# Laying out anew the jobs that take row maxima in a causal attention

### What is the reference?

```python
q, k_self, v_self = (qkv[:, :, 0], qkv[:, :, 1], qkv[:, :, 2])
k = jnp.concatenate([k_self, k_ctx], axis=1)
v = jnp.concatenate([v_self, v_ctx], axis=1)
scores = jnp.einsum('bthd,bshd->bhts', q, k) * scale
mask = (j >= t) | (j <= i)
scores = jnp.where(mask, scores, -jnp.inf)
attn = jax.nn.softmax(scores, axis=-1)
attn_out = jnp.einsum('bhts,bshd->bthd', attn, v).reshape(b, t, d)
x = x + attn_out
...
```

### What was edited?

Two heads of the 64-row tile are written to partitions 0 to 63 and 64 to 127 of one bank and reduced together. Pieces of several heads that fit into 512 columns lie side by side in a bank and are reduced by one instruction. The last tile is cut at 512, 973 and 1,101 keys instead of 512, 845 and 1,101. Jobs are counted by group and no longer by head; a head's slot, the transposed maxima and the transfers to the query stack follow.

```diff
 def max_slot(h, i):
-    return QH * (FULL if i == 0 else (i - 1) % FULL) + h
+    return QH * (FULL if i == 0 else (i - 1) % FULL) + (h if i else h // 2)
+
+def max_base(h, i):
+    return 0 if i else WINDOW * (h % 2)
+
+def causal_pieces(end, rows):
+    cuts = [0] + [end - rows - (end - rows) % BANK] * (end - rows >= BANK) + [end]
+    if end > 2 * BANK:
+        cuts = [0, BANK, end - rows, end]
+    return list(zip(cuts, cuts[1:]))
...
-        cuts = list(range(0, end, BANK)) + [end]
-        if cuts[-1] - cuts[-2] < rows:
-            cuts[-2] = end - HALF
-        for piece, (c0, c1) in enumerate(zip(cuts, cuts[1:])):
-            mask = (0, c1 - c0 - rows, rows) if c1 == end else None
-            jobs.append((rows, 1, c1 - c0, i, piece, ((AT[i], 0, c0, c1 - c0, mask),)))
-    return jobs
+        pieces = causal_pieces(end, rows)
+        stacked = 1 if i else 2
+        for piece, (c0, c1) in enumerate(pieces):
+            m = c1 - c0
+            mask = lambda at: (0, at + m - rows, rows) if c1 == end else None
+            count = min(QH // stacked, BANK // m)
+            for at in range(0, QH, stacked * count):
+                heads = range(at, at + stacked * count)
+                parts = tuple(Part(h, max_base(h, i), rows, AT[i], m * n, c0, m, mask(m * n))
+                              for n in range(count) for h in heads[stacked * n:stacked * (n + 1)])
+                jobs.append((at + stacked * count, Job(parts, count, m, max_slot(at, i), 1, piece)))
+    return [job for _, job in sorted(jobs, key=lambda one: one[0])]
...
-FIRST_JOBS = 6
+FIRST_JOBS = 4
...
-    ring = lambda g, q: [("ring", g, q, h, j) for h in range(QH) for j in range(len(jobs_of(g)))]
+    ring = lambda g, q: [("ring", g, q, j) for j in range(len(jobs_of(g)))]
...
-    shift_dmas = lambda g, q: 0 if rows_of(g, q) else len(tiles_of(kinds * g))
+    shift_dmas = lambda g, q: 0 if rows_of(g, q) else len(tiles_of(kinds * g)) + (0 in tiles_of(kinds * g))
...
-                    ins = pe.matmul(bk[0:rows, c:c + m], qs[q][0:KR, h, query:query + rows],
+                    ins = pe.matmul(bk[base:base + rows, c:c + m], qs[q][0:KR, h, query:query + rows],
...
-                dst = nmx[0:rows, q % 2, slot:slot + QH * (n - 1) + 1:QH, piece]
-                src = bk[0:rows, 0:n * wd].rearrange("p (t n) -> p t n", t=n)
+                dst = nmx[:, q % 2, slot:slot + step * (n - 1) + 1:step, piece]
+                src = bk[:, 0:n * wd].rearrange("p (t n) -> p t n", t=n)
                 dve.tensor_reduce(dst, src, AX.X, ALU.max, negate=True).then_inc(ring.done["v"], 1)
...
-    order = tag(0, [("begin",)] + head + [("kept",)] + vals[:EARLY_VALS] + spread(ring0, vals[EARLY_VALS:], 4, 20))
+    order = tag(0, [("begin",)] + head + [("kept",)] + vals[:EARLY_VALS] + spread(ring0, vals[EARLY_VALS:], 3, 15))
```

More of the change, by code:

```diff
@@ L77 @@
 Step = namedtuple("Step", "func shots gives masks")
+Job = namedtuple("Job", "parts count width slot step piece")
+Part = namedtuple("Part", "h base rows query col key width cover")
 def max_slot(h, i):
-    return QH * (FULL if i == 0 else (i - 1) % FULL) + h
+    return QH * (FULL if i == 0 else (i - 1) % FULL) + (h if i else h // 2)
[6 more added lines that the diff above has]
+    return list(zip(cuts, cuts[1:]))
 def causal_ring_jobs(c):
@@ L102, in window_ring_jobs @@
     tiles = [i for i in CHUNKS[c] if i]
-    return [(P, FULL, w, tiles[0], 0,
-             tuple((AT[i] - WINDOW, w * n, S + AT[i] - WINDOW, w, (0, w * n, w)) for n, i in enumerate(tiles)))]
+    return [Job(tuple(Part(h, 0, P, AT[i] - WINDOW, w * n, S + AT[i] - WINDOW, w, (0, w * n, w))
+                      for n, i in enumerate(tiles)), FULL, w, max_slot(h, tiles[0]), QH, 0) for h in range(QH)]
 def causal_keys(blk):
@@ L171, in shift_tokens @@
         return [("shift", g, q)]
-    tiles = sorted({i for job in jobs_of(g) for i in range(job[3], job[3] + job[1])})
-    return [("row", g, q, i) for i in tiles]
-FIRST_JOBS = 6
+    return [("row", g, q, i) for i in CHUNKS[g] if i or jobs_of is causal_ring_jobs]
+FIRST_JOBS = 4
 def attention_tokens(jobs_of, steps_of, kinds, lag, lead, settle):
     groups = [(c, q) for c in range(len(CHUNKS)) for q in range(NQ)]
-    ring = lambda g, q: [("ring", g, q, h, j) for h in range(QH) for j in range(len(jobs_of(g)))]
+    ring = lambda g, q: [("ring", g, q, j) for j in range(len(jobs_of(g)))]
     steps = [(q, kinds * g + kind, s) for g in range(len(CHUNKS)) for kind in reversed(range(kinds)) for q in range(NQ)
@@ L760, in step @@
             elif what == "ring":
-                g_, q, h, j = args
+                g_, q, j = args
                 wait_stacked(g_, q)
-                rows = ring_jobs[g_][j][0]
-                for query, c, key, m, cover in ring_jobs[g_][j][5]:
+                for h, base, rows, query, c, key, m, cover in ring_jobs[g_][j].parts:
                     if cover:
                         m0, to, mn = cover
-                        pe.matmul(bk[0:rows, to:to + mn], identb[0:rows, 0:rows], mask[0:rows, m0:m0 + mn], start=True,
-                                  stop=False, skip_group_check=True)
-                    ins = pe.matmul(bk[0:rows, c:c + m], qs[q][0:KR, h, query:query + rows],
+                        pe.matmul(bk[base:base + rows, to:to + mn], identb[0:rows, 0:rows], mask[0:rows, m0:m0 + mn],
+                                  start=True, stop=False, skip_group_check=True)
+                    ins = pe.matmul(bk[base:base + rows, c:c + m], qs[q][0:KR, h, query:query + rows],
                                     ks[q][0:KR, h, key:key + m], start=cover is None, stop=True, skip_group_check=True)
@@ L779, in step @@
                 for h in range(QH):
-                    slot = max_slot(h, i)
-                    ins = pe.matmul(bk[KR:KR + 1, h * P:h * P + ROWS[i]], nmb[:, q % 2, slot:slot + 1], identb[:, 0:ROWS[i]],
+                    slot, base = max_slot(h, i), max_base(h, i)
+                    ins = pe.matmul(bk[KR:KR + 1, h * P:h * P + ROWS[i]], nmb[:, q % 2, slot:slot + 1],
+                                    identb[:, base:base + ROWS[i]],
                                     start=True, stop=True, skip_group_check=True)
@@ L859, in tensor @@
         return step, None
-    slots_of = lambda g_: FULL * QH + (QH if first and g_ == 0 else 0)
+    slots_of = lambda g_: FULL * QH + (QH // 2 if first and g_ == 0 else 0)
     def scalar(act):
@@ L887, in step @@
                     slot = max_slot(0, i)
-                    act.dma_start(qs[q][KR:KR + 1, :, q0:q0 + ROWS[i]],
-                                  nmT[slot:slot + QH, q % 2, 0:ROWS[i]]).then_inc(shift_loaded[q % 2], 16)
+                    if i:
+                        act.dma_start(qs[q][KR:KR + 1, :, q0:q0 + ROWS[i]],
+                                      nmT[slot:slot + QH, q % 2]).then_inc(shift_loaded[q % 2], 16)
+                    for b in range(0 if i else 2):
+                        act.dma_start(qs[q][KR:KR + 1, b::2, q0:q0 + ROWS[i]],
+                                      nmT[slot:slot + QH // 2, q % 2, WINDOW * b:WINDOW * (b + 1)])                           .then_inc(shift_loaded[q % 2], 16)
                     q0 += ROWS[i]
@@ L1071, in step @@
             elif what == "ring":
-                g_, q, h, j = args
-                rows, n, wd, i0, piece, _ = ring_jobs[g_][j]
-                slot = max_slot(h, i0)
-                dst = nmx[0:rows, q % 2, slot:slot + QH * (n - 1) + 1:QH, piece]
-                src = bk[0:rows, 0:n * wd].rearrange("p (t n) -> p t n", t=n)
+                g_, q, j = args
+                _, n, wd, slot, step, piece = ring_jobs[g_][j]
+                dst = nmx[:, q % 2, slot:slot + step * (n - 1) + 1:step, piece]
+                src = bk[:, 0:n * wd].rearrange("p (t n) -> p t n", t=n)
                 dve.tensor_reduce(dst, src, AX.X, ALU.max, negate=True).then_inc(ring.done["v"], 1)
-                if h == QH - 1 and j == len(ring_jobs[g_]) - 1:
+                if j == len(ring_jobs[g_]) - 1:
                     dve.wait_ge(*ring.emptied(token))
@@ L2449, in attention @@
                 t[n] = put_projection(f"{n}_{tag}", shape, dt)
-            slots, wide = (FULL * QH + QH, max(WIDTH)) if first else (FULL * QH, HALF)
+            slots, wide = (FULL * QH + QH // 2, max(WIDTH)) if first else (FULL * QH, HALF)
             for n, shape in (("probs", [P, t["nprobs"], 2, 2, wide]), ("oT", [P, 2, wide])):
```

### Where does the old version spend its time?

The page is one execution under the profiler, slowest core; times in us unless marked ns, Lnnn a source line. Parts: engine busy times, 40 slices in busy tenths (PEclk is TensorE's granted clock), DMA queues, the critical chain, the costliest instruction groups (busy, mean ns, idle before and its releaser), DMA issues.

```text
span 385.3 us, 7667 instructions; the slowest of 8 cores (383.6 to 385.3 us)
## 1 busy us (share of the span) xinstructions
PE 348.5 (90%) x2815; PEld 235.5 (61%) x2815; DVE 258.5 (67%) x638; ACT 195.2 (51%) x340; POOL 131.2 (34%) x265
## 2 busy tenths in 40 slices
PE   5997889989989989789799899999979997989995
PEld 2555434444444444349698675677756877878995
DVE  5566889879988898108765785675127685498841
ACT  1364035636774656876072449755525544245450
POOL 3144001020643264120331174828704203436450
PEclk9998899999999999999899999999999999999999
DMA  7469996750000000000001997951670000000000
GB/s 227 119 87 126 130 127 72 259 193 3 2 0 2 2 0 3 3 0 4 2 0 37 111 108 112 233 173 50 206 269 1 2 0 3 2 0 1 2 29 27
DMA packets 16458, 26.26 MB, mean 68 GB/s; under 512 B 2650, under 2 KB 11802, under 8 KB 15650
## 3 DMA queue, kind: packets, MB, share of 16 engines
q1 hardware_dynamic: 16246, 25.76, 33.8%
q10 hardware_dynamic: 176, 0.02, 0.0%
HBM read 16.49 MB, written 0.53 MB: 44 GB/s over the span
## 4 chain that ended last, share of the span: by engine, by line
PE 66%; DVE 18%; ACT 7%; issue 5%; POOL 2%; ACTq 0%; POOLq 0%; DVEq 0%
PE banks L829 10%; PE banks L805 8%; PE banks L769 7%; DVE nmx_causal L1077 6%; PE banks L245 5%; PE banks L742 4%; PE banks L1245 4%; PE banks L2221 3%; PE banks L310 3%; PE banks L767 3%; PE banks L759 2%; PE banks L854 2%; PE banks L1917 2%; PE banks L840 2%; PE banks L2266 2%
## 5 line engine op out<-in xcount | busy, mean ns | idle before, releaser
L1077 DVE TENSOR_REDUCE nmx_causal<-banks 64x1 f32<-64x512 f32 (+5 forms) x176 | 88.3, 548 | 9.8 <-PE banks L769 7.8
L953 ACT ACTIVATE probs_causal<-banks 128x640 f32<-128x640 f32 (+3 forms) x84 | 64.8, 798 | 38.3 <-PE banks L805 24.0
L769 PE MATMUL banks<-ks_causal,qs_causal 96*64 96x512 bf16 (+5 forms) x176 | 56.7, 338 | 2.5 <-DVE nmx_causal L1077 1.5
L805 PE MATMUL banks<-qs_causal,ks_causal 97*128 97x256 bf16 (+4 forms) x256 | 41.1, 270 | 2.9 <-ACT probs_causal L953 2.9
L676 POOL TENSOR_SCALAR_AFFINE_SELECT probs_causal<-probs_causal 128x512 f32<-128x512 f32 (+3 forms) x24 | 13.2, 551 | 80.0 <-ACT probs_causal L953 79.9
L829 PE MATMUL banks<-probs_causal,v_causal 128*17 128x256 f32 (+4 forms) x512 | 39.0, 377 | 1.4 <-ACT oT_causal L964 1.2
L805 PEld LDWEIGHTS banks<-qs_causal,ks_causal 97*128 97x128 bf16 (+1 forms) x256 | 22.5, 100 | 13.0 <-ACT probs_causal L953 6.1
L769 PEld LDWEIGHTS banks<-ks_causal,qs_causal 96*128 96x128 bf16 (+1 forms) x176 | 17.4, 100 | 20.6 <-DVE nmx_causal L1077 9.8
L676 POOL TENSOR_SCALAR_AFFINE_SELECT probs_window<-probs_window 128x512 f32<-128x512 f32 (+1 forms) x40 | 21.6, 547 | 16.7 <-ACT probs_window L953 15.0
L1077 DVE TENSOR_REDUCE nmx_window<-banks 128x2 f32<-128x384 f32 x32 | 17.4, 557 | 9.4 <-PE banks L769 9.2
L310 PE MATMUL banks<-identb 128*128 128x512 bf16 x63 | 16.9, 412 | 4.8 <-POOL near L629 4.3
(11 more groups left out here) (284 smaller groups left out, 738.6 us busy)
## 6 DMA issues: line engine op xcount, KB each, us to landing
ks_causal<-parts_causal SPq DMA_DIRECT2D x24, 137.6 KB
fs_weighted<-in_fside SPq DMA_DIRECT2D x4, 616.0 KB, 4.2
raw_ff<-in_L_xattn_w SPq DMA_DIRECT2D x2, 1024.0 KB, 8.0
qs_causal<-parts_causal SPq DMA_DIRECT2D x24, 72.0 KB
qs_window<-parts_window SPq DMA_DIRECT2D x24, 64.0 KB, 4.1
ks_window<-parts_window SPq DMA_DIRECT2D x12, 99.2 KB
xk_causal<-in_x_keys SPq DMA_DIRECT2D x2, 512.0 KB, 5.1
wk_folded<-in_L_xattn_wk SPq DMA_DIRECT2D x1, 1024.0 KB, 6.3
```

The source lines that it names most:

```text
L769: ins = pe.matmul(bk[0:rows, c:c + m], qs[q][0:KR, h, query:query + rows], ks[q][0:KR, h, key:key + m], start=cover is None, stop=True, sk ...
L805: ins = pe.matmul(banks[0:nk, at + side, o:o + n], ks[q][0:kr, 2 * pair + side, key:key + nk], qs[q][0:kr, 2 * pair + side, q0:q0 + n], st ...
L953: ins = act.activation(dst, src, ACT.Exp, scale=DH ** -0.5)
L1077: dve.tensor_reduce(dst, src, AX.X, ALU.max, negate=True).then_inc(ring.done["v"], 1)
```

### How long did it take before?

| what | before |
|---|---|
| time, median of 3 runs | 388.47 us (387.43 to 394.39) |
| profiled execution: time, span of the slowest core | 387.02 us, 385.3 us |
| busy: TensorE, VectorE, ScalarE, GpSimd | 348.5, 258.5, 195.2, 131.2 us |
| chain that ended last: TensorE, VectorE, ScalarE, issue | 66%, 18%, 7%, 5% |
| of it, the causal maxima's reductions and the ring matmuls | 6%, 7% |
| causal reductions: first and last start | 38.8 us, 151.3 us |

### What was predicted before the run?

In the causal stage VectorE's row maxima were taken to set most of the pace, TensorE's matmuls the rest. Of 10.7 us saved, 6.7 return on the path, less 1.7: net 5 us, so 383.5 us, between 379 and 388.

### Faster or slower?

Run time went up by 3.1%.

| | before | after |
|---|---|---|
| time, median | 388.47 us | 400.28 us (399.46 to 401.14, 4 runs) |
| ratio to before | | 1.031 (95% interval 1.027 to 1.036): slower |
| span, slowest core of the profiled run | 385.3 us | 398.6 us |
| mean granted TensorE clock, lowest and highest core | 0.987, 0.996 | 0.951, 0.972 |
| VectorE, causal reductions: busy, count | 88.3 us, 176 | 81.5 us, 136 |

A forecast was written before the change was run, and what follows sets the result against it.

The forecast's parts named there:

- VectorE loses 40 jobs and 4,712 columns, 10.7 us: Causal stage, VectorE's row maxima: 5.0 us from 4,712 fewer columns and 5.7 us from forty fixed parts, of 88.3 us.
- 6.7 us of it come back on the path of the stage: Causal stage: about 2.5 us before the first scores, 3.3 in the first chunk's three later groups, 0.9 in the second chunk.
- The half that was counted there: After the first scores TensorE is nearly as full, so half of 6.6 us and half of 1.7 us were counted.
- 23.0 us of waits of TensorE's weight loads: Causal stage: TensorE's weight loads wait for the maxima 23.0 of 90 us, so the maxima set most of the pace.
- One more transfer for each of two groups and the changed interleaving cost 1.7 us: Causal stage: the row shift's added transfers, and waits from changed interleaving of jobs and scores, take 1.7 us off the gain.
- The strongest way to the other side: After the first scores TensorE is the limit; larger jobs hold banks longer, stalling scores: 389 us; no separate chance given.

### Why was the prediction wrong?

The forecast was 383.5 us, faster by 5; the kernel took 400.28 us, slower by 3.1%. **The main cause is TensorE's clock.** ScalarE issues four transfers in a row at two places of the causal stage, at the second with a 1.9 us weight split behind them, and holds back the exponentials; TensorE waits 2.46 and 2.87 us (core 0), where it waited 0.87 us or not at all, and its granted clock falls to half after each wait, on every core. With the two waits merely filled with matmuls on dummy data, everything else as changed, the clock stayed at 2.4 GHz and the kernel took 390.33 us, 10 us less. With the transfers issued by SyncE, so that ScalarE holds nothing back, it took 386.61 us.

Point by point:

- *VectorE loses 40 jobs and 4,712 columns, 10.7 us.* The mechanism was right. Mean times count fell by 176 x 548 - 136 x 632 ns = 10.5 us. Busy time fell only from 88.3 to 81.5 us, since reductions that follow each other overlap, on average by 46 ns before and 33 after (mean times count less busy time, over the count): means summed up overstate what the engine gives back.
- *6.7 us of it come back on the path of the stage: 2.5 before the first scores, 4.2 behind them.* Two thirds of it came: with the transfers issued by SyncE and the same order in the tail in both kernels, the stretch from the first to the last reduction is 4.4 us shorter with the new jobs (105.9 against 110.3 us, mean of 8 cores). From the first reduction to the first exponential it is 2.8 us shorter (14.6 against 17.4), as forecast; behind that only 1.6 (91.3 against 92.9), and 2.2 between cores that had neither a fall of the clock nor a wait for a late transfer there (90.1 against 92.3). The half that was counted there leaned on 23.0 us of waits of TensorE's weight loads, which run beside its matmuls. The matmuls themselves stood still for the reductions for only 2.2 us between 60 and 150 us. That fits what came back; that it is the reason no run shows.
- *One more transfer for each of two groups and the changed interleaving cost 1.7 us.* **This is the step that failed.** The 1.7 us were an allowance for waits that no row stood behind, with no clock in it. With all shift transfers taken off ScalarE the changed kernel took 386.61 us, 13.7 us less, while the same move gave the kernel before 2.3 us (387.27 to 384.95 us): the term is about 11.4 us, and most of it is the clock, as the 10 us of the filled waits show. The added transfer alone is small: with both halves moved by one transfer the kernel still took 397.96 us. The place of the weight split is the larger part: with that one pass put back ahead of the shift it took 393.13 us. What the new order of jobs adds to the first wait was not tried by itself.
- *The strongest way to the other side: TensorE is the limit, larger jobs hold a bank longer and stall the scores, 389 us.* The scores did stall, but not on the banks of the jobs: with ScalarE freed and all jobs as changed these stalls were gone. And no clock was in that price.
- *Nothing was said of the later layers.* Their order is planned from estimated times, and fewer jobs changed it. Restoring the old order there, beside the moved transfers, brought 386.61 to 382.38 us. Two waits of 1.12 and 1.77 us that vanish are 2.9 of these 4.2 us; 0.3 lie between the two series (the kernel before took 387.60 and 387.27 us beside them). The rest may go with longer low-clock stretches after 310 us, some 14 us long, that the two slowest cores showed in the run with the new order. Why they did was not tried.

So the change's own idea is worth 2.6 us (382.38 against 384.95 us, both with the transfers off ScalarE), and its side effects cost about 15 us: 400.28 - 382.38 = 17.9, less some 2.3 that the moved transfers gave the kernel before (387.27 to 384.95 us).

The Trainium skill, on the page "TensorE: Matmul & The Clock Gate", section "HAM oscillation — how this bites in real kernels", tells of a kernel whose waits for DMA put its TensorE back to the low clock again and again. The trace agrees in kind, though the waits are for ScalarE: two falls behind two waits, and 10 us regained by filler. The Trainium skill's page "DMA: Bandwidth & Descriptors", section "Issuing engines are not separate DMA queues", says that another issuing engine only saves the sequencer's time to start a transfer, since all share the same DMA engines. The trace agrees: ScalarE gained back 3.35 and 2.40 us, but with the transfers moved TensorE waited up to 1.94 us on some cores for such a transfer, issued while weight loads were still under way.

### What carries over to other kernels?

When a change takes tokens away, list everything that is placed by counting them or by a planner's clock, and compare the order on every engine before and after, down to the last layer. Transfers issued by an engine that also does compute are instructions in its stream: look at what stands right behind them, and at who runs dry meanwhile. Read what a faster neighbour gives TensorE from the waits of its matmuls, not from those of its weight loads: here 2.2 us of the former, not 23.0 us of the latter, fitted what came back, in this one case. On TensorE price a wait of a few microseconds with the slow stretch that may follow it (3 to 14 us here), and test it by filling the wait, which separates the clock from the wait in one run.

### What did the runs show of the hardware?

- A transfer's issue held ScalarE 0.60 us when no loads ran (1.19 us for two) and more while weights were being loaded: 0.89 us (1.78 for two), and in the kernel with three transfers one took 1.25 us.
- Issues that stand behind a long pass of ScalarE ran beside it: 1.42 us of the three issues' 1.80 lay within the 1.90 us split in the kernel before (94.60 to 96.02). A pass that stood behind the issues began when they ended (97.52 and 97.57 us in the changed kernel).
- The fall of the clock does not follow from one wait alone. After 1.46 to 2.87 us at the two shifts it fell on every core, after 1.12 us it held on every core. But in the kernel before with its transfers issued by SyncE three cores fell to half near 136 us, though no wait between 118 and 137 us was longer than 0.66 us; the others had the same waits and kept their clock. And TensorE's wait of 2.06 us for a pass of VectorE in the last layer (fold_folded) left the clock whole on core 0 of the kernel before (320.66 us), while in the changed kernel the same wait, near 326 us, was followed by a fall. The stretches after that wait, before and then after (clock third from the end):

```profile
322.00:324.00 2.00, 2.00 (x19) 1.95 (x18) 1.53 (x5) 0.57 (x3) 0.04 (x1) 1.00 0.00 0
```

```profile
328.00:330.00 2.00, 2.00 (x8) 1.65 (x7) 0.85 (x2) 0.90 (x3) 0.00 (x0) 0.50 0.00 0
```
